# A graph layer that counts four node groups instead of three, without a raw first pass of gathers

**Profile.** How to read it: one execution, slowest core, us unless ns; L and a number is a source line. 1 busy time by engine, 2 the same in 40 slices (tenths; PEclk the granted TensorE clock), 3 DMA queues, 4 the chain that set the end, 5 groups by cost and what they waited for, 6 DMA issues and landing times.

```text
span 1782.4 us, 32537 instructions
## 1 busy us (share of the span) xinstructions
PE 1453.0 (82%) x6531; PEld 1172.9 (66%) x6532; DVE 776.0 (44%) x1635; ACT 393.2 (22%) x720; POOL 1362.6 (76%) x2098
## 2 busy tenths in 40 slices
PE   0046677677799899888889999888788999999997
PEld 0023344455577777676768888676676888888776
DVE  8666745456422125544553223544544232333332
ACT  0000011121212023322322213332232122333223
POOL 3976888888888888688888888557866857678870
PEclk9986668788898999988989999899898999999999
DMA  7854565665687776566667777446555866557760
GB/s 249 330 187 118 165 183 165 174 181 165 191 248 238 238 207 192 152 189 185 194 179 235 247 230 207 118 118 177 162 154 152 258 189 199 150 170 203 203 187 18
DMA packets 132287, 334.47 MB, mean 188 GB/s; under 512 B 18528, under 2 KB 63229, under 8 KB 130535
## 3 DMA queue, kind: packets, MB, share of 16 engines
q0 software_dynamic: 81984, 267.98, 52.4%
q10 hardware_dynamic: 46248, 48.38, 8.6%
q1 hardware_dynamic: 3936, 16.62, 2.4%
HBM read 313.70 MB, written 19.20 MB: 187 GB/s over the span
## 4 chain that ended last, share of the span: by engine, by line
PE 40%; POOL 22%; issue 20%; DVEq 9%; DVE 6%; DMA 2%; POOLq 1%; ACT 0%; SPq 0%; ACTq 0%
POOL rows L382 15%; PE ps_blk L516 15%; PE ps_agg L455 8%; POOL idx L352 5%; PE ps_win L443 5%; PE ps_y L524 4%; PE ps_blk L498 3%; PE ps_blk L503 2%; DVEq L872 2%; POOL rows L367 2%; DMA rows<-x_parts,idx 2%; DVEq L862 2%; DVE hot_key L877 1%; PE ps_win L430 1%; DVEq L886 1%
## 5 line engine op out<-in xcount | busy, mean ns | idle before, releaser
L382 POOL DMA_INDIRECT rows<-x_parts,idx x1008 | 1031.5, 1023 | 327.4 <-PE ps_agg L455 167.1
L516 PE MATMUL ps_blk<-cell,wih_sb 128*128 128x250 f32 x2400 | 545.9, 385 | 2.9 <-issue 1.8
L516 PEld LDWEIGHTS ps_blk<-cell,wih_sb 128*128 128x128 f32 x2400 | 463.3, 195 | 71.1 <-issue 10.1
L455 PE MATMUL ps_agg<-rows,onehot 128*125 x1204 | 366.9, 460 | 163.4 <-DVE onehot L886 106.3
L455 PEld LDWEIGHTS ps_agg<-rows,onehot 128*125 128x125 f32 x1204 | 255.7, 217 | 240.7 <-issue 181.9
L886 DVE SCALAR_TENSOR_TENSOR onehot<-iota_f,tile_first,dst_u 128x500 f32 x301 | 223.9, 746 | 256.1 <-PE ps_agg L455 156.9
L352 POOL COPY idx<-src_sb 128x1 int32 x1044 | 282.8, 271 | 15.5 <-issue 8.8
L643 ACT ACTIVATE cell<-ps_blk,bg_sb 128x250 f32<-128x250 f32 x300 | 140.8, 470 | 526.0 <-PE ps_blk L516 526.0
L872 DVE TENSOR_SCALAR rel<-key,span_key x213 | 52.6, 247 | 260.6 <-issue 184.5
L430 PE MATMUL ps_tr<-hot_key,hot_lo 128*128 x344 | 74.9, 340 | 92.6 <-issue 56.3
L877 DVE TENSOR_TENSOR hot_key<-iota_h,rel 128x980 f16 x213 | 140.8, 661 | 0.1
(11 more groups left out here) (120 smaller groups left out, 830.4 us busy)
## 6 DMA issues: line engine op xcount, KB each, us to landing
hot_key<-in_xb ACTq DMA_DIRECT2D x21, 896.0 KB, 6.4
rows<-x_parts,idx POOLq DMA_INDIRECT x1008, 3.7
x_t<-in_xT ACTq DMA_DIRECT2D x25, 250.0 KB
x_n<-in_x ACTq DMA_DIRECT2D x25, 250.0 KB
out<-y ACTq DMA_DIRECT2D x25, 250.0 KB
x_parts<-wih_sb SPq DMA_DIRECT2D x4, 1024.0 KB, 6.4
wih_sb<-in_x ACTq DMA_DIRECT2D x6, 512.0 KB, 8.0
x_parts<-cell SPq DMA_DIRECT2D x2, 1024.0 KB, 7.1
```

Of the source, the lines that this page charges most:

```text
L382: g.indirect_dma_start(rows_f[:, k * QC + j, :], None, x_parts, bass.IndirectOffsetOnAxis(ap=idx[:, k, j:j + 1], axis=0)).then_inc(landed[ ...
L455: ins = mm(o, onehot[:, hot * QC + j, 0:TN], rows[:, ds(slot + j, 1), :].squeeze(1), start=(first and j == 0), stop=False)
L516: last = mm(o, wih_sb[:, k, col:col + P], h_t[:, k, :], start=(k == 0), stop=(k == KH - 1))
```

**Starting point.**

| | before |
|---|---|
| time, median of 3 (lowest to highest) | 1782.69 us (1780.28 to 1783.39) |
| the profiled execution's own time | 1784.37 us |
| its span | 1782.4 us |
| TensorE busy (matmuls) | 1453.0 us, 82% |
| GpSimd busy | 1362.6 us, 76% |
| VectorE busy | 776.0 us, 44% |
| ScalarE busy | 393.2 us, 22% |
| mean granted TensorE clock | 0.907 |

**Reference program.**

```python
src, dst = edge_index            # 200,000 edges, dst sorted, denser at low node numbers
agg = segment_sum(x[src], dst, num_segments=6250)      # x is [6250, 256], float32
h = relu(agg @ W_rel + b_rel + x @ W_root)             # 512 wide
gates = h @ W_ih.T + b_ih + b_hh
i, f, g, o = split(gates, 4, axis=-1)
c = sigmoid(i) * tanh(g)
h_lstm = sigmoid(o) * tanh(c)
out = layernorm(x + h_lstm @ W_fc + b_fc)
```

**Modification.**

`DENSE` goes from 3 to 4: 952 gathers are left of 1,036, there is one more dense product, and 25 more windows. Three windows are counted by themselves ahead of the first turn, and every window turn has slots for eight windows. The first seven steps are gathered from `x_parts` like the others, once all of it is written; GpSimd makes the low part of every piece of x, VectorE only the high parts, and nine pieces fit instead of seven. Index columns are copied one step ahead of their gathers.

```diff
-DENSE = 3
+DENSE = 4
+EARLY_WINDOWS = 3
-FIRST_SLOTS, SLOTS = (2, 2, 2, 2), (2, 1, 2, 1)
+FIRST_SLOTS, SLOTS = (2, 2, 2, 2), (2, 2, 2, 2)
-IDX_AHEAD = 2
+IDX_AHEAD = 1
-PARTS = 7
-POOL_PIECES = 3
+PARTS = 9
 def make_turns():
-    turns, w, tile_group = [], 0, DENSE
+    turns, w, tile_group = [], EARLY_WINDOWS, DENSE
...
@@ sync
-            sp.wait_ge(gathered, 2 * RING)
-            with sp.Fori(1, (steps + (RING - 1)) // RING) as r:
+            with sp.Fori(0, (steps + (RING - 1)) // RING) as r:
...
@@ gpsimd
-            for i in range(POOL_PIECES):
+            for i in range(X_PIECES):
                 low = piece(i)[:, :, 1, :]
                 pool.wait_ge(piece_high, i + 1)
-                g.tensor_tensor(low, low, piece(i)[:, :, 0, :], ALU.subtract).then_inc(piece_split_pool, 1)
+                g.tensor_tensor(low, low, piece(i)[:, :, 0, :], ALU.subtract).then_inc(piece_split, 1)
...
-            for k in range(RING):
-                ahead = k + IDX_AHEAD
-                chunk = chunk_of(pool.snap(0 * steps + ahead))
-                pool.wait_ge(idx_copied, k * QC + QC)
-                if ahead >= RING:
-                    for j in range(QC):
-                        pool.wait_ge(landed[ahead - RING][j], 16)
-                pool.sem_inc(steps_begun, 1)
-                for j in range(QC):
-                    g.indirect_dma_start(
-                        rows_f[:, k * QC + j, D_IN:D_ROW], None, x,
-                        bass.IndirectOffsetOnAxis(ap=idx[:, k, j:j + 1], axis=0)).then_inc(landed[k][j], 16)
-                    copy_index(chunk, ahead, j)
             for i in range(PARTS + 1):
                 pool.wait_ge(piece_out[i], 16 * max(len(range(i, X_WHOLE, PARTS)), 1))
-            with pool.Fori(1, (steps + (RING - 1)) // RING) as r:
+            with pool.Fori(0, (steps + (RING - 1)) // RING) as r:
...
@@ tensor (and the like on scalar and vector, ahead of the turns)
+            windows(0, EARLY_WINDOWS)
...
@@ vector
-            split_pieces(3, PARTS)
+            for i in range(2, 5):
+                high_part(i)
...
-            split_pieces(PARTS, X_PIECES)
-            for k in range(RING):
-                split_gathered(k)
+            for i in range(5, X_PIECES):
+                high_part(i)
```

More of the change, by code:

```diff
@@ L177, in gnn_kernel @@
         rstd = sb("rstd", [TN, 2])
[L178 to L181, removed]
+        wrel_sb = sb("wrel_sb", [P, KI, D_H])
+        wroot_sb = sb("wroot_sb", [P, KI, D_H])
         wih_sb = sb("wih_sb", [P, KH, 3 * D_H])
+        wfc_sb = sb("wfc_sb", [P, KH, D_OUT])
         brel_sb = sb("brel_sb", [P, KH])
@@ L194, in gnn_kernel @@
         wih_flat = wih_sb[:, :, :].rearrange("p k n -> p (k n)")
-        flat_a = adj[:, :, :].rearrange("p k n -> p (k n)")
+        x_at = (QPC + 1) * CHUNK
         size = XR * D_ROW
-        parts = [wih_flat[:, i * size:(i + 1) * size] for i in range(3)] + [cell_flat[:, 0:size], w_sb[:, 0:size]]
-        parts += [flat_a[:, 7900 + i * size:7900 + (i + 1) * size] for i in range(2)]
+        parts = [flat[:, x_at + i * size:x_at + (i + 1) * size] for i in range(5)]
+        parts += [wih_flat[:, i * size:(i + 1) * size] for i in range(3)] + [cell_flat[:, 0:size]]
         parts = [piece.rearrange("p (r h d) -> p r h d", r=XR, h=2) for piece in parts]
@@ L207, in piece @@
             return rest if i == X_WHOLE else parts[i % PARTS]
[L209 to L213, removed]
         def piece_source(i):
@@ L219, in piece_target @@
             return x_parts_rest if i == X_WHOLE else x_parts_body[:, i * XR:(i + 1) * XR, :, :]
+        flat_a = adj[:, :, :].rearrange("p k n -> p (k n)")
         below = flat_a[0:QP, 0:SPANS * QPC]
         counts = flat_a[0:QP, 7400:7400 + 2 * TILES + 2 * SPANS + 1]
-        dst_i = hot_key[:, :, :, :, :].rearrange("p s q k c -> p (s q k c)")[:, 0:2 * CHUNK_COLS].bitcast(i32)
+        dst_i = flat_a[:, 5200:5200 + CHUNK_COLS].bitcast(i32)
         row = flat_a[0:1, 3200:3200 + 10 * 200].rearrange("p (r c) -> p r c", r=10)
         row_i = flat_a[0:1, 6800:6800 + 200].bitcast(i32)
[L226 to L232, removed]
+        tile_end = flat_a[:, 11400:11400 + TILES]
+        span_first = flat_a[:, 11500:11500 + SPANS]
+        span_end = flat_a[:, 11700:11700 + SPANS]
+        wide = flat_a[:, 2200:2200 + CHUNK_COLS]
+        src_part = flat_a[:, 8190:8190 + CHUNK_COLS].bitcast(i32)
+        src_high = flat_a[:, 9800:9800 + CHUNK_COLS].bitcast(i32)
         ps_agg = [pb(f"ps_agg{a}", [P, 512]) for a in range(2)]
@@ L245, in gnn_kernel @@
         piece_high = sem("piece_high")
-        piece_split_pool = sem("piece_split_pool")
-        piece_split_dve = sem("piece_split_dve")
-        raw_high = sem("raw_high")
+        piece_split = sem("piece_split")
         piece_out = [sem(f"piece_out{i}") for i in range(PARTS + 1)]
@@ L302, in _ @@
             for i in SP_PIECES:
-                wait_split(sp, i)
+                sp.wait_ge(piece_split, i + 1)
                 sp.dma_start(piece_target(i), piece(i)).then_inc(piece_out[i % PARTS], 16)
@@ L314, in _ @@
             sp.wait_ge(table_ready, 1)
-            steps = sp.value_load(table[0:1, T_STEPS:T_STEPS + 1], min_val=2 * TILES, max_val=MAX_STEPS)
-            sp.wait_ge(gathered, 2 * RING)
-            with sp.Fori(1, (steps + (RING - 1)) // RING) as r:
+            steps = sp.value_load(table[0:1, T_STEPS:T_STEPS + 1], min_val=2, max_val=MAX_STEPS)
+            with sp.Fori(0, (steps + (RING - 1)) // RING) as r:
                 for k in range(RING):
@@ L338, in _ @@
                             pattern=[[-1, P]], channel_multiplier=1).then_inc(const_made, 1)
-            for i in range(POOL_PIECES):
+            for i in range(X_PIECES):
                 low = piece(i)[:, :, 1, :]
                 pool.wait_ge(piece_high, i + 1)
-                g.tensor_tensor(low, low, piece(i)[:, :, 0, :], ALU.subtract).then_inc(piece_split_pool, 1)
+                g.tensor_tensor(low, low, piece(i)[:, :, 0, :], ALU.subtract).then_inc(piece_split, 1)
             pool.wait_ge(table_ready, 1)
             pool.wait_ge(edges_in, 32)
-            steps = pool.value_load(table[0:1, T_STEPS:T_STEPS + 1], min_val=2 * TILES, max_val=MAX_STEPS)
+            steps = pool.value_load(table[0:1, T_STEPS:T_STEPS + 1], min_val=2, max_val=MAX_STEPS)
             group0 = pool.value_load(table[0:1, T_GROUP0:T_GROUP0 + 1], min_val=0, max_val=2 * STEPS)
@@ L686, in _ @@
             for i in range(PARTS, X_WHOLE):
-                act.wait_ge(piece_out[i % PARTS], 16 * (i // PARTS))
+                act.wait_ge(piece_out[i - PARTS], 16)
                 act.dma_start(piece(i)[:, :, 1, :], piece_source(i)).then_inc(piece_in[i], 16)
             for i in ACT_PIECES:
-                wait_split(act, i)
+                act.wait_ge(piece_split, i + 1)
                 act.dma_start(piece_target(i), piece(i)).then_inc(piece_out[PARTS if i == X_WHOLE else i % PARTS], 16)
-            for i in range(PARTS + 1):
-                act.wait_ge(piece_out[i], 16 * max(len(range(i, X_WHOLE, PARTS)), 1))
+            windows(0, EARLY_WINDOWS, 0)
             act.wait_ge(gate_bias_ready, 1)
@@ L731, in high_part @@
                                 HIGH_BITS, None, ALU.bitwise_and).then_inc(piece_high, 1)
[L733 to L754, removed]
             link(v.memset(row[:, :, :], 0.0))
@@ L765, in _ @@
             high_part(0)
-            high_part(1)
             col = 0
@@ L779, in _ @@
             v.tensor_reduce(counts[:, col:col + 1], below[:, 0:QPC], AX.X, ALU.add).then_inc(counts_ready, 1)
-            high_part(2)
+            high_part(1)
             dve.wait_ge(counted, 1)
```

**Predicted.** GpSimd was taken to bound the kernel until about 1,100 us, TensorE behind it. From 1783 us, 103 us of gain was subtracted and 150 us of added work added: about 1830 us, predicted as 1826 us, range 1760 to 1875.

**After the run.** The edit cost 9.5% of the run time.

| | before | after |
|---|---|---|
| time, median (lowest to highest) | 1782.66 us (1779.31 to 1784.56) | 1951.12 us (1949.0 to 1957.66) |
| span of the profiled execution | 1782.4 us | 1948.5 us |
| TensorE busy, matmul records | 1453.0 us, 6531 | 1562.7 us, 6880 |
| GpSimd busy | 1362.6 us, 76% | 1263.5 us, 65% |
| mean granted TensorE clock | 0.907 | 0.884 |

The ratio is 1.0952, 95% interval 1.0937 to 1.0967. The forecast was 1826 us, range 1760 to 1875: the direction was right, the size was not.

A forecast was written before the change was run, and what follows sets the result against it.

The forecast's parts named there:

- rival at 1,735 us: If last-group windows hide under gates and GpSimd limits until 1,000 us, only gathers' 125 us and product's 43 us count; faster 0.25.
- Copying indices one step ahead costs little: On GpSimd, an index copy is 0.27 us and the gathers of a step cover it; no cost was added.
- 103: Gain subtracted from 1783 us in the sum; the second counted group was estimated to finish 90 to 115 us earlier.
- GpSimd first, TensorE behind it: GpSimd sets the pace until about 1,100 us; behind that TensorE does, at 472 matmuls in 100 us without windows, 390 with.
- priced all 84 gathers at GpSimd's pace: Gathers removed from the early stage, at 1.45 to 1.57 us each, save 122 to 132 us; the start gives some back.
- 43 for the product: Behind the second counted group, a fourth dense product on TensorE costs 127.8/3 = 43 us.
- 80 for windows: The fourth group's 25 windows, at least 50 pairs, cost about 80 us in TensorE idle time, clock and matmuls.
- 28 for the turn: The fourth counted group's own turn costs 28 us on TensorE; before, it lay under the removed group's gathers.
- 10 for packing: Three window turns of 8 in place of four of 6 cost say 10 us more.
- the forecast's 134: Matmuls in the fourth counted group's own turn, priced at 472 in 100 us, giving 28 us.
- VectorE has less to hide under: Three window turns of 8 instead of four of 6 leave VectorE less cover, say 10 us more.

**Why the direction was right and the size was wrong.**

**The main cause.** The kernel takes 168 us longer for two reasons, each shown by itself. Counting a fourth group, with the windows packed eight to a turn, costs 107 us: put alone into the kernel before, it gives 1891 us. Copying index columns one step ahead costs 62 us on top: put back to two steps, the changed kernel takes 1889 us. Put alone into the kernel before, the one-step copies cost 92 us (1876 us), so the two costs do not simply add; which share each gets depends on the order. The new start costs nothing that can be measured (1889 against 1891 us). Of the 107 us, 33 are packing alone (1816 us with three groups and eight windows to a turn), 75 the fourth group itself (in rounded medians).

The forecast of 1826 us was 125 us too low. Called a mark here is the moment at which a counted group's turn is finished; before the change the second mark is at 1117.7 us. Some 76 of the 125 us arose up to the second mark, 32 behind it, and 15 in two sums: the prediction added 150 us where its own terms gave 161, and rounded 1830 down to 1826. Its rival at 1,735 us, in which the last group's windows hide under gates, has such a slip too, for 1783 - 125 + 43 is 1701; and the windows did not hide, as the 98 us below show.

**"Copying indices one step ahead costs little": wrong, and the largest error.** It was argued that a copy is 0.27 us and that four gathers cover it. But the copy that a step waits for last is now the operation right before its first gather. Its duration is not the price; the time from its end until the gather starts is, 0.86 us against 0.16 us when a whole step lies between. 0.70 us for four gathers that take some 6 us is 11% of GpSimd's pace. So the second counted group was finished 27 us earlier than before the change, not 103. With two-step copies it was 80.

The Trainium skill, "Perfetto Trace Analysis", section "DMA Instruction — SWDGE (GPSIMD)", says that the end of such an instruction in a profile is the end of writing its descriptors, not of the transfer. The trace agrees: a gather record is 0.97 to 1.5 us and its rows land 3.6 us after issue (median). So GpSimd's pace is that of its records and the gaps between them, and the transfers go on behind them.

**GpSimd first, TensorE behind it: right, but the border lay earlier than 1,100 us.** The prediction said that GpSimd sets the pace up to the second counted group and TensorE behind it. Behind the second group TensorE does: with one-step copies alone in the kernel before, the third group loses 1 us, and in the changed kernel the stretch behind the second mark is 858 us with either kind of copy. In the second group GpSimd was no longer the limit for most of the time. Before the change TensorE waits 42.6 us for gathered rows from 150 to 700 us and not at all from 700 to 1,100 us, and one-step copies alone cost 49 us in the first group and 22 in the second. In the changed kernel they cost 56 us up to the first mark (694.2 against 638.5 us) and nothing more in the second group.

This also bears on the size of the gain. The prediction priced all 84 gathers at GpSimd's pace, for 90 to 115 us up to the second mark, and with two-step copies 80 were measured. From 700 to 1,100 us, GpSimd's wait for places in the ring that TensorE has not freed grew from 23.2 to 83.0 us (total, times, longest; the kernel before, then the changed kernel with two-step copies):

```profile
POOL rows L382 <- PE ps_agg L455: 23.2, 7, 11.7
...
POOL rows L359 <- PE ps_agg L432: 83.0, 7, 23.6
```

So part of the time saved on GpSimd there became waiting. The second group's tighter packing lies ahead of the same mark as well; how the missing 23 us divide was not measured.

**What the fourth group adds: the list was right, one size clearly too small.** Behind the second mark 161 us were forecast (43 for the product, 80 for windows, 28 for the turn, 10 for packing) and 193 were measured. The product is 170.2/4 = 43 us, as forecast. The windows are 98 us instead of 80: with the windows of the later groups left out, the fourth group is that much shorter. The turn of the counted group is nearly as forecast: its stretch is 35 us (1791.8 to 1827.2 in the changed kernel with two-step copies), but 22 of its 167 matmuls sum the next gathered group, which has to be done anyway. Its own 144 are 31 us at 472 in 100 us; the forecast's 134 stand in no row. Packing may be some 16 us for the third group, if the 33 us for two are halved, instead of 10. These make about 188 us; 5 us stay open.

**"VectorE has less to hide under": wrong engine for the windows' price.** The prediction saw VectorE's masks as what tight packing exposes. Leaving out one mask of every pair (a pair is one batch of two masks and the four matmuls that read it) gained 21 us, about half of it before the first mark. TensorE's own control is the table load, the register arithmetic and the loop that stand before each pair. Taking the table load and the loop out of the spans of the second to fourth group, with everything else kept, gained 58 us (1901.5 to 1843.9 us). Where two windows are counted one after the other, the first takes 1.15 us and the second 4.8 us: before each of the second one's pairs TensorE has nothing queued and stands idle 1.3 to 1.5 us, with its masks ready. The first window's control runs under the gate matmuls queued ahead of it. When the control is gone the second window takes 3.0 us, and then VectorE's masks are what it waits for.

This explains much of a window's price, not the 33 us of packing. It is only argued that slots of (2, 1, 2, 1) hide more windows under queued matmuls than (2, 2, 2, 2): with eight windows to a turn and nothing else changed, these gaps grow by 7 us (56.3 to 63.6 us), TensorE's waits for gathered rows by 15 us, which does not account for 33. Packing was not tried without the control.

The Trainium skill, "TensorE: Matmul & The Clock Gate", section "Architectural detail: the array is 16× 32×32, not 1× 128×128", gives TensorE a queue of 64 instructions. The trace agrees as far as it goes: the 24 gate matmuls of 5.3 us stand ahead of a first window, and that window's pairs come without a gap. No run here shows the depth itself.

**Where the gain of 84 gathers went.** With two-step copies the second mark comes 80 us earlier, and that is all that is gained. Behind it GpSimd was ahead anyway: over the whole run it waits 334.9 us for ring places that TensorE has not freed, against 167.1 us before. The work taken from it was paid for on TensorE, at a mean clock of 0.90 to 0.91 in the three later groups, against 0.98 in the third and the fourth when the windows are left out. With TensorE's control taken out it is 0.92 to 0.94, against 0.90 with it. So a slower clock goes along with the windows and their gaps and may be part of their price; the two parts were not separated.

**What to carry to other kernels.**

Moving work from one engine to another pays only where the first sets the pace. Find that stretch by marks that both kernels pass and by who waits for whom in it, and price the new work in the stretch where it lands. Shortening a software pipeline by one stage can cost the time from the end of the producer to the start of the consumer, once per step (0.70 us more here), so read that gap from the trace and not the producer's duration. Small loops with register control on the engine that sets the pace belong behind a queue of long work, one at a time; in this kernel the second of two in a row stood exposed.

**What was not expected of the hardware.**

A step that waits for an index copy made just before it (0.19 us long) leaves GpSimd idle for 0.86 us or a little more before its first gather, 202 times in one run and 176.8 us in all, where an operation that needs nothing new starts after 0.16 us. Where in these 0.86 us the time goes was not looked into.

With nothing queued ahead, TensorE's control before a group of four short matmuls opens 1.3 to 1.5 us, against 0.74 to 0.95 us for the matmuls themselves. Setting one register more for each of 150 spans, on TensorE and VectorE, made the kernel 12 us slower (1901.5 against 1889.5 us, each beside runs of the same kernel before, at 1783.6 and 1783.9 us), on average 0.08 us a span.
